# One bit operation in place of two in the rounding of an FP4 quantizer on VectorE

### Which function is being tuned?

```python
_GRID = [0.0, 0.5, 1.0, 1.5, 2.0, 3.0, 4.0, 6.0]
_MID = [0.25, 0.75, 1.25, 1.75, 2.5, 3.5, 5.0]
def fp4_quant_dequant(x):                  # blocks of 16 along the last axis
    scale = maximum(max(abs(xb)) / 6.0, 1e-12)
    xn = xb / scale
    return _GRID[searchsorted(_MID, abs(xn))] * sign(xn) * scale
def fp4_linear(x, w):
    return fp4_quant_dequant(x) @ fp4_quant_dequant(w).T
h = silu(fp4_linear(x, w_gate)) * fp4_linear(x, w_up)
out = x_residual + fp4_linear(h, w_down)
```

### What does the change do?

For each normalized value the kernel makes a number whose size sets the rounding step, adds it to the value and takes it away again. Before, it masks the exponent (one operation), takes the maximum with 1.0 (a second), and multiplies by 1.5 x 2^22 within the two rounding operations. After, the value is negated; one operation masks two exponent bits and sets others, so that its result is 1.5 x 2^23 or 1.5 x 2^24 for values from 2 or from 4 on, and far smaller below; the two rounding operations take the maximum with 1.5 x 2^22 themselves. A call of `quantize` thereby has eight instructions in place of nine.

```diff
-                v.step(dve.scalar_tensor_tensor(out=q3, in0=blocks, scalar=1.0 - 2.0 ** -22, in1=wide(inv),
+                v.step(dve.scalar_tensor_tensor(out=q3, in0=blocks, scalar=2.0 ** -22 - 1.0, in1=wide(inv),
                                                 op0=ALU.mult, op1=ALU.mult))
-                v.step(dve.tensor_scalar(qt[:, 0:n].bitcast(I32), qx[:, 0:n].bitcast(I32), 0x7F800000, None,
-                                         ALU.bitwise_and))
-                v.step(dve.tensor_scalar(qp[:, 0:n], qt[:, 0:n], 1.0, None, ALU.max))
+                v.step(dve.tensor_scalar(qp[:, 0:n].bitcast(I32), qx[:, 0:n].bitcast(I32), 0x40800000, 0x0B400000,
+                                         ALU.bitwise_and, ALU.bitwise_or))
                 v.step(dve.scalar_tensor_tensor(out=qt[:, 0:n], in0=qp[:, 0:n], scalar=1.5 * 2.0 ** 22,
-                                                in1=qx[:, 0:n], op0=ALU.mult, op1=ALU.add))
-                v.step(dve.scalar_tensor_tensor(out=qx[:, 0:n], in0=qp[:, 0:n], scalar=-1.5 * 2.0 ** 22,
-                                                in1=qt[:, 0:n], op0=ALU.mult, op1=ALU.add))
+                                                in1=qx[:, 0:n], op0=ALU.max, op1=ALU.add))
+                v.step(dve.scalar_tensor_tensor(out=qx[:, 0:n], in0=qp[:, 0:n], scalar=1.5 * 2.0 ** 22,
+                                                in1=qt[:, 0:n], op0=ALU.max, op1=ALU.subtract))
                 return dve.tensor_tensor(blocks, q3, wide(top), ALU.mult)
...
-                        v.enter(i, 2 * 8)
+                        v.enter(i, 2 * 7)
```

### What did one profiled run look like?

The page is one execution under the profiler, slowest core; times in us unless marked ns, Lnnn a source line. Parts: engine busy times, 40 slices in busy tenths (PEclk is TensorE's granted clock), DMA queues, the critical chain, the costliest instruction groups (busy, mean ns, idle before and its releaser), DMA issues. The chain is left out here.

```text
span 1499.1 us, 24331 instructions
## 1 busy us (share of the span) xinstructions
PE 1234.9 (82%) x7003; PEld 880.0 (59%) x7003; DVE 1104.0 (74%) x2827; ACT 880.6 (59%) x1493; POOL 118.4 (8%) x253
## 2 busy tenths in 40 slices
PE   3888888888874899999999969979999999614675
PEld 2555555555563677877777753457777776412554
DVE  6666666666559677777777773869988888696997
ACT  3555555555443789988898874666666666012332
POOL 0101010101003000000000000000000000002462
PEclk9999999999955899999999987989999999856798
DMA  5000000000000111111111100000000000000000
GB/s 181 2 1 0 0 0 0 0 0 0 1 1 0 46 48 44 46 45 42 42 49 42 48 9 1 1 1 1 1 0 0 0 0 0 11 5 1 14 14 28
DMA packets 21852, 27.12 MB, mean 18 GB/s; under 512 B 1665, under 2 KB 11378, under 8 KB 21810
## 3 DMA queue, kind: packets, MB, share of 16 engines
q1 hardware_dynamic: 21810, 26.61, 5.9%
HBM read 24.37 MB, written 2.23 MB: 18 GB/s over the span
## 5 line engine op out<-in xcount | busy, mean ns | idle before, releaser
L1075 DVE TENSOR_TENSOR ffn_hl<-ffnw_w1n,ffn_hh 128x512 fp32r<-128x512 f32 x256 | 172.0, 690 | 96.0 <-ACT ffn_hh L1057 90.7
L601 ACT ACTIVATE att_prob<-bank 128x384 f32<-128x384 f32 x256 | 111.6, 488 | 169.2 <-PE bank L427 169.2
L1051 ACT ACTIVATE ffnw_w1n<-bank,ffn_b1T 128x512 f32<-128x512 f32 x256 | 176.1, 688 | 28.1 <-PE bank L1017 17.0
L1492 ACT ACTIVATE delta_kwq<-bank 128x512 f32<-128x512 f32 x192 | 182.4, 1154 | 13.9 <-PE bank L1435 13.9
L676 DVE TENSOR_REDUCE att_mx<-bank 128x3 f32<-128x384 f32 x256 | 130.2, 552 | 70.7 <-PE bank L413 70.7
L1057 ACT ACTIVATE ffn_hh<-ffnw_w1n 128x512 fp32r<-128x512 f32 x256 | 162.0, 633 | 8.0
L1445 PE MATMUL bank<-delta_mkq,const 128*128 128x256 f32 x256 | 120.9, 640 | 5.4 <-DVE delta_corr L1523 5.4
L1435 PE MATMUL bank<-delta_kq,delta_sel 128*128 (+1 forms) x512 | 116.2, 381 | 0.0
L1015 PE MATMUL bank<-ffn_xh,ffn_w1h 128*128 (+1 forms) x256 | 102.0, 398 | 2.3 <-DVE ffnw_w2n L1116 2.3
L1435 PEld LDWEIGHTS bank<-delta_kq,delta_sel 128*128 128x128 f32 x512 | 96.2, 190 | 12.5
L1025 PE MATMUL bank<-ffn_hh,ffn_w2h 128*128 128x512 f32 x256 | 101.2, 395 | 0.7 <-DVE ffn_hl L1075 0.7
(11 more groups left out here) (235 smaller groups left out, 2637.4 us busy)
## 6 DMA issues: line engine op xcount, KB each, us to landing
ffnw_w2n<-gates SPq DMA_DIRECT2D x64, 256.0 KB, 3.2
x<-in_L_attn_x SPq DMA_DIRECT2D x4, 512.0 KB, 6.1
ffnw_w2n<-in_L_ffn_w SPq DMA_DIRECT2D x1, 2048.0 KB
out_x<-x SPq DMA_DIRECT2D x8, 256.0 KB, 2.2
const<-in_const SPq DMA_DIRECT2D x1, 400.0 KB
fp_wdn<-in_L_ffn_w_down SPq DMA_DIRECT2D x1, 176.0 KB, 2.4
gates<-ffn_gT SPq DMA_DIRECT2D x8, 16.0 KB
fp_wgn<-in_L_ffn_w_gate SPq DMA_DIRECT2D x2, 64.0 KB, 1.9
```

What stands on the lines that cost most here:

```text
L601: act.activation(prob[:, g % 2, r, :], bank[A_BANK + r][:, 0:3 * P], ACT.Exp).then_inc(p_ready, 1)
L1051: act.activation(hid[:, n % 4, :], bank[n % 4][:, :], ACT.Gelu_apprx_tanh, bias=b1T[:, n:n + 1]).then_inc(hid_ready, 1)
L1075: dve.tensor_tensor(hl[:, n % 4, :], hid[:, n % 4, :], hh[:, n % 4, :].bitcast(F32), ALU.subtract).then_inc(hl_ready, 1)
L1492: act.activation(to[:, :, e:e + 2].rearrange("p n e -> p e n"), bank[RING[m % EARLY]][:, :].rearrange("p (e n) -> p e n", e=2), ACT.Identi ...
```

### How fast was the old version?

| what | value |
|---|---|
| time of the profiled execution | 1500.85 us |
| its span | 1499.1 us |
| VectorE busy, whole span | 1104.0 us (74%) |
| TensorE busy, whole span | 1234.9 us (82%) |
| stretch from 1307 to 1372 us (fourth norm): VectorE / TensorE / GpSimd busy | 57.37 / 10.47 / 0.49 us of 65 |
| stretch from 1407 to 1435 us (two blocks): VectorE / TensorE / GpSimd busy | 27.23 / 21.10 / 18.00 us of 28 |
| stretch from 1435 to 1463 us (two blocks): VectorE / TensorE / GpSimd busy | 27.22 / 20.72 / 17.45 us of 28 |

### Faster or slower?

Run time went down by 0.6%.

The change makes the kernel faster by 0.6%: the ratio to the kernel before is 0.994, with a 95% interval of 0.9926 to 0.9954, which is 9.0 us (6.9 to 11.1) of the 1503.58 us that twelve executions of the kernel before have as their median. The median after is 1495.47 us; one of its twelve executions took 3831.17 us and is in no ratio, and the median of the other eleven is 1494.64 us. The profiled execution after took 1497.75 us, its span 1496.0 us.

What follows compares the result with a forecast made beforehand. From 1307 us on the kernel was taken to be bound by VectorE. One instruction fewer in each of 15 calls removes 13.6 us, less 1.8 us lost in the blocks leaves 11.8 us: 1489.1 us, between 1486.3 and 1492.6.

Steps and rivals of the forecast that it cites:

- the sums for the norm and the blocks: Removed time: 9.3 us in the eight blocks, less 1.8 us lost there; 2.8 us in the four norm chunks.
- The operation of two bit steps as fast as one of one step, the maximum as cheap as the multiplication: In the quantizer: new bit operation lasts as long as the old; a maximum in rounding costs what the multiplication did.
- The forecast's rival: In the blocks: two bit steps take two passes, each block gains a microsecond, end near 1514.6 us; slower 0.02.
- 1.8 us lost in the blocks to GpSimd: In the blocks: waits for GpSimd and contention moved to other instructions take back 1.8 us together.
- 13.6 us of removed time: 15 quantizer calls: 9.3 us blocks, 2.8 norm, 0.7 two weights, 0.35 third, with about 0.04 us between instructions.
- three waits of 0.45 us: In every other block GpSimd follows by half of VectorE's 0.9 us, so three blocks lose about 0.45 us each.
- 0.5 us of moved contention: In the blocks: contention with GpSimd that moves to other VectorE instructions costs another 0.5 us.
- that leaves 11.8 us: Whole kernel: 13.6 us removed less 1.8 us lost in the blocks is a saving of 11.8 us.

### Why was the prediction wrong?

The forecast was 1489.1 us, between 1486.3 and 1492.6, by a saving of 11.8 us; measured were 1495.47 us and a saving of 9.0 us (6.9 to 11.1). It was right on the direction and on the sums for the norm and the blocks, wrong on what it left out behind them, and wrong on its base.

**The main cause of the gain.** One instruction is gone from a serial row of VectorE instructions, in each of 15 calls. The norm became 4.1 us shorter (63.78 to 59.68) and the eight blocks 7.7 us (108.01 to 100.27). With the new rounding in the norm alone the norm took 59.69 us and the blocks 108.07; with it in the blocks alone, 63.76 and 100.27. Each stage pays for itself.

**The operation of two bit steps as fast as one of one step, the maximum as cheap as the multiplication: right.** At 1024 elements the bit operation takes 694 ns with two bit steps and with one; the second rounding operation takes 2083 ns with the maximum and 2082 with the multiplication. The forecast's rival, two passes at the undoubled rate and an end near 1514.6 us, is out by the same 694 ns.

**1.8 us lost in the blocks to GpSimd: right in sum, not in its parts.** The forecast took 13.6 us of removed time (its own terms add up to 13.75) less three waits of 0.45 us and 0.5 us of moved contention. The blocks came out at 7.7 us for 7.8 forecast. But the waits of VectorE for GpSimd behind the first block grew by 1.84 us (0.74 to 2.58), not by 1.35, and at other places: two of the blocks that waited before no longer do, and two that did not wait now wait 1.12 and 0.94 us. The contention did not grow: VectorE's busy time in the blocks fell by 9.37 us (104.92 to 95.55), slightly more than the 9.27 us of the removed instruction. In a second trace of each kernel the two parts came out otherwise, waits up by 1.02 us (1.57 to 2.59) and the other instructions 0.49 us longer, with the blocks 7.96 us shorter. So the sum holds (1.7 and 1.5 us), and how it splits is a matter of the single execution; that the forecast's parts added up to it was in part luck.

That the products of GpSimd make these waits is read from the trace: VectorE is released by the last of four products that GpSimd runs in 7.42 us without a pause, where one of them takes 0.93 us when VectorE is idle. With half of each product left out the waits were gone, but VectorE waited 2.9 us for TensorE instead, so that run does not settle it. The Trainium skill's page "GPSIMD Engine Reference" (Key points) says that GpSimd shares its SBUF interfaces with VectorE and contends with VectorE instructions that have two SBUF inputs or run in a mode of two ports. The trace agrees for the first kind: a rounding operation, with two inputs, lasts 1.62 us alone and 2.23 beside GpSimd's products, while the maximum over blocks, with one input, lasts 1.62 us with a product of GpSimd beside it (the first block) and without one (the second). The bit operation, with one input but at 0.90 us nearly twice as fast for the same elements, lasts 1.50 beside GpSimd; which mode it runs in, the trace doesn't name.

**The step that failed: the sum ended with VectorE's last quantization ("that leaves 11.8 us"), as if the end behind it kept its length.** It did not. From VectorE's last product to the end of the span the kernel took 10.04 us before and 12.08 us after, since the last contraction (TensorE's products of the last block with the down weights) ran at the lower of TensorE's two clock levels (0.5, 1.2 GHz) and took 4.98 us in place of 2.94. A second trace of each kernel gave 4.96 and 2.94 us. With TensorE kept busy by added products up to the last turn (its transposes of the last quantized block), the work from that turn to the last addition took 5.99 us with either rounding, where the plain kernels need 7.18 and 9.22: it is the clock and nothing else that parts the ends. A smaller part is 0.33 us ahead of the first block (9.54 to 9.87 us from GpSimd's first copy to VectorE's first maximum): there TensorE's level rose 4.7 us after GpSimd's first copy before, and 5.4 us after it in the new kernel. The sum that fits is 4.1 + 7.7 - 2.0 - 0.3 = 9.5 us, inside the measured interval; 11.8 is outside it.

Why the clock comes back later in the new kernel, measured from the last turn, is not settled. Putting 1.86 us of work back into the last quantization left the contraction at the lower level (5.49 us). And the kernel before reached its 2.94 us in two ways: in its second trace the contraction of the block ahead of the last was the slow one (5.22 us), at no cost, as VectorE was still quantizing. So the loss at the end is shown for the traces taken, and that every execution has it is likely but not shown.

**The base was off too.** The forecast subtracted from 1500.93 us, the median of three executions. Twelve gave 1503.58. The code ahead of the norm is the same in both kernels, but the norm began at 1307.73 and 1312.82 us in two traces of the kernel before, and at 1314.10 and 1308.31 in two of the kernel after. This adds 2.65 us to the miss in absolute time, and a spread of the single execution of several us that a range of 6.3 us, set from three executions 1.5 us apart, did not allow for. Either error alone would have left the time inside the range: 1503.58 less 11.8 is 1491.8 us, and 1500.93 less the measured 9.0 is 1491.9. Of the 6.4 us between 1489.1 and 1495.47, 2.65 are the base, 2.3 the end and the start of the blocks, 0.8 the one execution of 3831.17 us that the median of twelve counts; the last 0.5 us or so lie within the interval of the times.

### What carries over to other kernels?

An instruction taken out of a serial row on the engine that sets the pace gives back its own time, stage by stage, and the traces of the halves add up; look for what the shorter row must then wait for. Follow the sum to the last instruction of the kernel: the work of other engines behind the last changed one can change its speed, and here 2.0 of 11.8 us went that way. Take the base from as many executions as its scatter asks for: three of them, 1.5 us apart, missed the median of twelve by 2.65 us. Where the medians scatter by more than the effect, compare the lengths of the changed stages in the traces: they came back within 0.2 us in repeated executions, while the same stage began up to 6.4 us apart.

### What did the runs show of the hardware that was not expected?

The last contraction, 12 products in 24 instructions, takes 2.94, 4.96, 4.98, 4.99 or 5.49 us, depending on when TensorE's granted clock comes back after the idle time ahead of it. Its length came back in a second trace of each plain kernel, in the kernel before by another course (the slow contraction one block earlier, 5.22 us). A plain product of two 128x128 f32 tiles appears as two instructions, 40 of them taking 9.10 us at the upper clock level (0.23 us each), while the 12 transposes of 128x128 f32 take 1.47 us (0.12 us each). With half of GpSimd's columns left out, its products went from 1672 ns to 1199 ns in the mean (old rounding), not to a half, while they ran beside VectorE.
